# Macaron layer: attention outputs weighed in one VectorE instruction, sums by halves on GpSimd, maxima merged, weight halves taken from PSUM

## The diff under test

Attention: VectorE multiplies the whole PSUM block of a pair (local and global part, both halves of the partitions with their sum columns, 272 columns) by the gate's shares in one instruction instead of two of 64 partitions x 128 columns. GpSimd picks the wanted columns, which differ between the two halves of the partitions, and so adds in two instructions of 64 partitions, each followed by a wait for its own semaphore and a nop. VectorE takes the negated local maxima of two duos in one instruction. First router: TensorE copies the high half of a weight piece into four PSUM banks by an identity matmul, and VectorE subtracts it from there, one group later than before.

```diff
+        psW = m.ps("psW", [P, 4, FFN // 2])
+            def copy_high(n):
+
+                pe.wait_ge(w_hi, n + 1)
+                if n > 0:
+                    pe.wait_ge(w_lo, n)
+                for q in range(4):
+                    ins = pe.matmul(psW[:, q, :], c["ident16"][:, :],
+                                    w_parts[n % 2][:, n // 2, 0, q * FFN // 2:(q + 1) * FFN // 2], start=True, stop=True)
+                ins.then_inc(w_copied, 1)
...
+                if first_time and exists(g + 2):
+                    copy_high(g + 2)
...
             def weights_low(n):
-                dve.wait_ge(w_hi, n + 1)
-                dve.scalar_tensor_tensor(w_parts[n % 2][:, n // 2, 1, :], w32[n % W_BUFS][:, :], W_FFN,
-                                         w_parts[n % 2][:, n // 2, 0, :],
-                                         ALU.mult, ALU.subtract).then_inc(w_lo, 1)
+                dve.wait_ge(w_copied, n + 1)
+                dve.scalar_tensor_tensor(w_parts[n % 2][:, n // 2, 1, :].rearrange("p (q n) -> p q n", q=4),
+                                         w32[n % W_BUFS][:, :].rearrange("p (q n) -> p q n", q=4), W_FFN,
+                                         psW[:, :, :], ALU.mult, ALU.subtract).then_inc(w_lo, 1)
...
-                if first_time and exists(g + 2):
-                    weights_low(g + 2)
+                if first_time and exists(g + 1):
+                    weights_low(g + 1)
...
-    parts = [m.sb(f"parts{b}", [P, 4, 2, HD]) for b in two]
+    parts = [m.sb(f"parts{b}", [P, 4, 2, VW]) for b in two]
...
-                sums = parts[half][:, :, :, :].rearrange("p (w u) g n -> p u w g n", u=2)
-                pool.tensor_tensor(out[sb][:, t, :, half, :, :], sums[:, :, :, 0, :], sums[:, :, :, 1, :],
-                                   ALU.add).then_inc(added[half], 1)
+                for a in two:
+                    if a == 1:
+                        pool.wait_ge(half_added[half], use(i, s, 4) + 1)
+                        pool.nop(nofuse=True)
+                    rows, first = slice(QT * a, QT * a + QT), (HD + 1) * a
+                    sums = parts[half][rows, :, :, first:first + HD].rearrange("p (w u) g n -> p u w g n", u=2)
+                    pool.tensor_tensor(out[sb][rows, t, :, half, :, :], sums[:, :, :, 0, :], sums[:, :, :, 1, :],
+                                       ALU.add).then_inc((half_added, added)[a][half], 1)
+                pool.wait_ge(added[half], use(i, s, 4) + 1)
+                pool.nop(nofuse=True)
...
             def maxima(i, s):
                 i, s = duo(i, s)
-                bank = s % 4
-                dve.wait_ge(scored[bank], use(i, s, 4) + 1)
-                dve.tensor_reduce(shift[bank][:, :], psS[:, bank, 0:GLOBAL].rearrange("p (u n) -> p u n", u=2),
+                first = s % 4 - 1
+                for bank in (first, first + 1):
+                    dve.wait_ge(scored[bank], use(i, s, 4) + 1)
+                dve.tensor_reduce(shift[s // 2 % 2][:, :, :],
+                                  psS[:, first:first + 2, 0:GLOBAL].rearrange("p w (u n) -> p w u n", u=2),
                                   AX.X, ALU.max, negate=True)
...
-                for a in two:
-                    rows, cols = slice(QT * a, QT * a + QT), slice((HD + 1) * a, (HD + 1) * a + HD)
-                    ins = dve.tensor_tensor(parts[b][rows, :, :, :], sums[rows, :, :, cols],
-                                            share[b][rows, :, :].unsqueeze(3).to_broadcast([QT, 4, 2, HD]), ALU.mult)
-                ins.then_inc(taken[b], 1)
+                dve.tensor_tensor(parts[b][:, :, :, :], sums[:, :, :, :],
+                                  share[b][:, :, :].unsqueeze(3).to_broadcast([P, 4, 2, VW]),
+                                  ALU.mult).then_inc(taken[b], 1)
...
-                    maxima(i, s + 8)
                     maxima(i, s + 9)
```

More of the change, by code:

```diff
@@ L240, in router_phase @@
         w32 = [m.sb(f"w32_{k}", [P, 2 * FFN]) for k in range(W_BUFS)]
-        w_in, w_hi, w_lo = each("w_in", W_BUFS), m.sem("w_hi"), m.sem("w_lo")
+        w_in, w_hi, w_lo, w_copied = each("w_in", W_BUFS), m.sem("w_hi"), m.sem("w_lo"), m.sem("w_copied")
+        psW = m.ps("psW", [P, 4, FFN // 2])
         w_parts = (c["w1"], c["w2"])
@@ L1539, in attention_phase @@
     pad_rows = m.sb("pad_rows", [P, 2])
-    shift = [m.sb(f"shift{b}", [P, 2]) for b in four]
+    shift = [m.sb(f"shift{b}", [P, 2, 2]) for b in two]
     peak = [m.sb(f"peak{b}", [P, 2, 2]) for b in two]
@@ L1566, in attention_phase @@
     turned, kept, split, p_hi = both("turned"), both("kept"), both("split"), m.sem("p_hi")
-    taken, added = both("taken"), both("added")
+    taken, added, half_added = both("taken"), both("added"), both("half_added")
     Q_LOADS, K_LOADS, V_LOADS = 2 * 2 * TILES_S, 2 * 3 * 2 + 1, 2 + 2 * 2
@@ L1860, in exps @@
                     ins = act.activation(prob[bank][:, u * LOCAL:(u + 1) * LOCAL], psS[:, bank, u * LOCAL:(u + 1) * LOCAL], ACT.Exp,
-                                         bias=shift[bank][:, u:u + 1])
+                                         bias=shift[s // 2 % 2][:, s % 2, u:u + 1])
                 ins.then_inc(exped[bank], 1)
```

## The program it belongs to

```python
attn_local  = softmax(scores  where |t - s| <= 64) @ v
attn_global = softmax(scores over the first 64 keys) @ v_g
gate = sigmoid(hidden_states @ Wg + bg)
out = (1.0 - gate) * attn_local + gate * attn_global
x = x + 0.5 * ffn(layernorm(x)); x = x + (out @ Wout + bout); x = x + 0.5 * ffn(layernorm(x))
```

## The kernel as it stood

| | |
|---|---|
| median of three runs | 3046.58 us (3045.35 to 3047.04) |
| profiled execution, own time | 3045.39 us |
| profiled execution, span | 3043.6 us |
| busy TensorE / VectorE / ScalarE / GpSimd, whole span | 85% / 55% / 52% / 57% |
| first 228 us (first router): VectorE / ScalarE / GpSimd busy | 152.44 / 76.22 / 167.57 us |
| 1100 to 1780 us (mostly attention): TensorE / VectorE / ScalarE / GpSimd busy | 546.75 / 600.52 / 538.79 / 487.50 us |

### One profiled run, no edit

One profiled execution on the slowest core, in us unless ns is written; L12 is line 12 of the kernel. 1 busy time (PEld: TensorE's weight loads), 2 busy tenths in 40 slices (PEclk: granted clock), 3 DMA queues, 4 the chain that ended last, 5 costly groups with the idle time before them and its releaser, 6 DMA issues. The chain is left out here.

```text
span 3043.6 us, 87355 instructions
## 1 busy us (share of the span) xinstructions
PE 2586.6 (85%) x27216; PEld 2222.5 (73%) x27217; DVE 1674.0 (55%) x4874; ACT 1573.9 (52%) x3496; POOL 1743.4 (57%) x1932
## 2 busy tenths in 40 slices
PE   4428999999999485688888888869939999999997
PEld 4427999999998253677777777746628999999987
DVE  6752333333332485799999999957853333333332
ACT  4323444444443364688888888843314444444443
POOL 6873444444444243588888888845754444444444
PEclk9999999999999798899999999989969999999999
DMA  8412333333333486444444334325512333333332
GB/s 270 171 51 43 49 49 49 49 49 48 49 49 51 119 206 150 90 101 93 95 92 98 91 91 106 89 67 178 186 37 43 49 49 49 48 49 49 49 49 46
DMA packets 430348, 254.37 MB, mean 84 GB/s; under 512 B 251671, under 2 KB 407960, under 8 KB 429978
## 3 DMA queue, kind: packets, MB, share of 16 engines
q1 hardware_dynamic: 369434, 180.11, 22.9%
q0 software_dynamic: 60800, 72.93, 14.6%
HBM read 162.30 MB, written 98.97 MB: 86 GB/s over the span
## 5 line engine op out<-in xcount | busy, mean ns | idle before, releaser
L1148 DVE SCALAR_TENSOR_TENSOR ffn_hT<-ffn_psH,ffn_hT 128x512 f16<-128x512 f32 x544 | 376.0, 691 | 1014.3 <-ACT ffn_hT L1110 1014.1
L1054 PE MATMUL ffn_psH<-ffn_xT,const_w 128*128 128x256 f16 x6528 | 739.3, 274 | 2.6 <-DVE ffn_xT L1141 1.6
L1068 PE MATMUL ffn_psY<-const_w,ffn_hT 128*128 x6528 | 734.9, 273 | 0.0
L1054 PEld LDWEIGHTS ffn_psH<-ffn_xT,const_w 128*128 x6528 | 640.6, 98 | 79.5 <-issue 3.5
L1068 PEld LDWEIGHTS ffn_psY<-const_w,ffn_hT 128*128 128x128 f16 x6528 | 638.8, 98 | 72.3
L1110 ACT ACTIVATE ffn_hT<-ffn_psH 128x512 f16<-128x512 f32 x544 | 324.6, 597 | 235.3 <-PE ffn_psH L1054 235.3
L1121 ACT ACTIVATE ffn_y<-ffn_psY,ffn_entry 128x256 f32<-128x256 f32 x272 | 114.2, 471 | 624.5 <-PE ffn_psY L1068 624.5
L1860 ACT ACTIVATE att_prob<-att_psS,att_shift 128x192 f32<-128x192 f32 x1024 | 347.7, 423 | 100.9 <-DVE att_probG L1916 99.2
L1636 POOL TENSOR_TENSOR att_probT<-att_prob,att_probT 128x512 f16<-128x512 f32 x320 | 370.9, 1159 | 25.6
L1796 PE MATMUL att_psT<-const_ident,att_prob 128*128 128x128 f32 x1536 | 265.5, 287 | 66.2 <-DVE att_probT L1923 62.6
L415 POOL DMA_INDIRECT scratch_list<-route_entry,route_slot_i x256 | 267.6, 1045 | 93.1 <-issue 82.9
(11 more groups left out here) (186 smaller groups left out, 4222.3 us busy)
## 6 DMA issues: line engine op xcount, KB each, us to landing
att_k<-scratch_ks SPq DMA_DIRECT2D x192, 96.0 KB
route_w<-in_L_ffn_W SPq DMA_DIRECT2D x16, 1024.0 KB, 6.2
att_v<-scratch_vs SPq DMA_DIRECT2D x32, 408.0 KB, 3.4
scratch_vs<-qkv_vrow SPq DMA_DIRECT2D x16, 544.0 KB, 4.5
att_v<-scratch_vs SPq DMA_DIRECT2D x32, 272.0 KB, 3.7
att_v<-scratch_vs SPq DMA_DIRECT2D x64, 136.0 KB, 3.6
route_x<-in_L_attn_hidden_states SPq DMA_DIRECT2D x16, 512.0 KB, 7.2
scratch_acc<-in_L_attn_hidden_states SPq DMA_DIRECT2D x16, 512.0 KB, 7.8
```

Of the source, the lines that this page charges most:

```text
L1054: ins = pe.matmul(psH[f2][:, f * SLOTS:(f + 1) * SLOTS], w1[:, wh, k * FFN + col:k * FFN + col + P], xT[b][xh][:, k, :], start=(k == 0 and ...
L1068: ins = pe.matmul(psY[b][:, h * D:(h + 1) * D], hT[b][hh][:, f, h * P:(h + 1) * P], w2[:, wh, f * D:(f + 1) * D], start=(f == 0 and (wh, h ...
L1148: dve.scalar_tensor_tensor(hT[b][1][:, 2 * f2:2 * f2 + 2, :].rearrange("p f n -> p (f n)"), psH[f2][:, :], 0.0, hT[b][0][:, 2 * f2:2 * f2 ...
```

## On the chip

The kernel now needs 1.9% more time.

| | before | after |
|---|---|---|
| median | 3045.97 us (3045.02 to 3047.04, 4 runs) | 3103.2 us (3101.73 to 3104.38, 4 runs) |
| profiled span | 3043.6 us | 3100.8 us |
| ratio after / before | | 1.0188, 95% interval 1.017 to 1.0205 |

The kernel became 1.9% slower. The 57.2 us between the two spans can be placed with one instruction that brackets attention, VectorE's maximum over the global scores, which runs 256 times.

The account below looks back on a forecast made before the run. The prediction took VectorE to pace attention before the change and GpSimd after it. Attention losing 33 us, less 20 us regained in the first router, made about 13 us slower: 3060 us, range 3010 to 3100.

Parts of the forecast that it names:

- The router: First router: with weight halves read from PSUM, list entries issue faster, 1.3 us back for each of 16 groups, 20 us.
- VectorE's savings: Attention: one weighing of 435 ns saves 0.13 us, merged maxima perhaps 0.05; about 0.2 us a pair, some 45 us.
- The size of attention's loss: Attention: GpSimd uses up its slack and sets the pace, so the stage loses 0 to 60 us, taken as 33.
- The step that failed: Attention: GpSimd needs 3.1 to 3.35 us a pair after the change, against about 3.1 before; 0 to 60 us lost.
- The pace before: Attention before the change: 155 pairs in a 500 us window including the lead-in, about 3.1 us each, set by VectorE.
- The pace after: Attention after the change: GpSimd sets 3.1 to 3.35 us a pair; the loss was taken as 33 us.
- The new work of the addition: GpSimd in attention: two full-cost additions, each with a wait and nop, take 0.5 to 0.7 us more a pair.
- a wait for itself with its nop: GpSimd in attention: the wait and nop behind each halved addition, estimated at 0.08 to 0.2 us.
- GpSimd's work in a pair before: Attention: 1.25 splits of 0.61 + 1.16 us with a 0.08 gap, and one addition of 0.32, make 2.63 us.
- The slack of 0.6 us a pair: GpSimd in attention before the change: 95.9 us of waiting over 190 casts, put at 0.6 us a pair.
- Half of the partitions took as long as all: GpSimd in attention: an addition over half of the partitions was assumed to cost as much as a full one, 0.32 us.

## Looking back

### Why the prediction gave the right direction and too small a loss

The prediction was slower by about 13 us; it is 57 us slower. The main cause is the one it named: **after the change GpSimd paces attention, because adding the outputs by halves, with a wait for itself behind each, takes it 0.76 us more in every pair of duos** (one step of the attention loop, 256 in all). Its slack was only 0.45 us. With one duo in eight split by VectorE instead of GpSimd and nothing else touched, the time fell from 3103.2 to 2990.83 us; with only the output part undone (two weighings, one addition, no wait) it fell to 3008.04 us.

- **The router: right.** Forecast 20 us back, because list entries no longer wait behind the weight subtraction. An entry issued during it took 2.30 us before and 0.96 after, attention starts 20.6 us earlier, and with the router's part of the change alone the kernel took 3023.87 us, 22.6 below before. Taking one operand from PSUM left the subtraction as long as it was (2.28 us). The Trainium skill, page "SBUF — State Buffer", section "Who interferes with whom", says that a VectorE instruction with two SBUF inputs contends with a GpSimd instruction that reads SBUF, and that one with at most one SBUF input, outside the two-port performance modes, does not. The trace agrees as far as it goes: the entry, whose slot numbers the kernel keeps in SBUF, took 2.30 us beside a subtraction with both inputs in SBUF and 0.96 beside one with a single input there. That it is the reading of SBUF that is held up is not shown by it.

- **VectorE's savings: right in size, and no use.** Forecast 435 ns for the weighing, 0.05 us less for the maxima and 0.2 us less a pair in all; measured 433 ns, and in the whole change VectorE is busy 531.80 / 195.5 = 2.72 us a pair, where it was 631.74 / 216 = 2.92. With the outputs weighed and added the old way the merged maxima gained 15.8 us, 0.06 us a pair. In the whole change VectorE's saved time became waiting: it waited for TensorE, which waited 133.6 us for GpSimd's splits (1300 to 1950 us).

- **The size of attention's loss: wrong.** The step that failed set a pair of 3.1 to 3.35 us, paced by GpSimd, against 3.1 us before; over 256 pairs that was 0 to 60 us, of which it took 33. Attention lost 74.7. Two terms of that sum were off, both to the same side and by about as much:
  - The pace before, 3.1 us a pair, came from a stretch that held the lead-in of attention. Inside the stage (1300 to 1950 us) it is 650 / 216 = 3.01 us. The 0.09 us are 23 us over 256 pairs.
  - The pace after was taken near the middle, at about 3.23 us (33 us above 3.1); inside the stage it is 650 / 195.5 = 3.32 us. That is another 23 us. The new work of the addition was put at 0.5 to 0.7 us and is 0.76, because a wait for itself with its nop was put at 0.08 to 0.2 us, from a gap of 0.08 us between a cast and the subtraction that waits for it. The gap is 0.15 us between the halves and 0.28 us behind the second, and without a wait the next instruction starts 0.05 to 0.06 us before the end of the last, which is lost too. Part of this was made up by luck: GpSimd's work in a pair before was put at 2.63 us and is 3.01 - 0.45 = 2.56.

  The slack of 0.6 us a pair, which the forecast named beside that sum, was too high for the same reason as the pace: of GpSimd's 95.9 us of waiting in that stretch, 36.5 lay before 1300 us. From 1300 to 1950 us it waits 97.2 us for ScalarE over 216 pairs: 0.45 us.

  With the measured terms the sum comes out: 0.76 us more, less 0.45 us of slack, is 0.31 us a pair, which is also 3.32 - 3.01. By 256 pairs that is 79 us, against the 74.7 measured for the stage.

- **Half of the partitions took as long as all: right.** The forecast assumed it; an addition took 298 ns for 64 partitions, 321 for 128. The waits cost more than the second instruction: 0.15 us between the halves and 0.34 us behind them, counting the lost overlap, against 0.30 us for the instruction.

- **TensorE's clock: a consequence.** The forecast had no word on it. Its mean granted level in attention fell from 1.00 to 0.96 in the slower kernel, between stretches at the full level (2.4 GHz) and some at the lower one (1.2 GHz), as from 1420 to 1423 us, right after two waits for GpSimd of 0.53 and 1.21 us. With one duo in eight moved to VectorE and the same instructions for the outputs it was 1.00. GpSimd, which set the pace, waited for ScalarE only 2.9 us of 650, so the lower clock did not hold it up.

What stays open: the halved additions without any wait between GpSimd's instructions were not run, so what the waits and the second instruction cost together is measured, and their shares are read from the timeline. One wait behind an undivided addition moved the time from 3008.04 to 3009.68 us, with overlapping ranges; what both waits cost the whole kernel without the second instruction is not shown.

### What to carry to other kernels

Moving work off the busiest engine pays only as long as the engine that takes it has slack, and slack is counted from its waits for others in the steady part of the stage, lead-in left out. An instruction cut by partitions is not cut in time, and here each wait of an engine for itself cost the overlap with the next instruction as well as the gap that the trace shows. When such a change has turned the balance, look for work that can be moved the other way before taking it back: here an even share of splits turned 57 us of loss into 55 us of gain, 17 us more than undoing the output part gave (2990.83 against 3008.04 us). With that share both VectorE and GpSimd are full.

### What the runs showed that had not been expected

In the first router TensorE's mean granted clock from 50 to 200 us fell from 1.00 to 0.59 with the change (0.57 with the router's part alone), although it had the copies to do besides: it was busy 85.56 instead of 70.67 us, 21.7 of them with copies. Why the clock fell there is open. The time was not touched, since GpSimd's list entries pace that stage: its cycle, from one power instruction (the lines with `route_line`) to the next, fell from 12.48 us to 11.13 us. Before, and then after:

```profile
70.00 1.04 POOL L407 TENSOR_TENSOR route_line<-route_ve,const_power 128x4 f32<-128x4 f32 x1
82.48 1.05 POOL L407 TENSOR_TENSOR route_line<-route_ve,const_power 128x4 f32<-128x4 f32 x1
```

```profile
64.37 1.04 POOL L408 TENSOR_TENSOR route_line<-route_ve,const_power 128x4 f32<-128x4 f32 x1
75.50 1.04 POOL L408 TENSOR_TENSOR route_line<-route_ve,const_power 128x4 f32<-128x4 f32 x1
```

Sixteen times 1.35 us are 21.6 us, about what the router's part alone gained (22.6 us).
